# Measuring the first attention block inside the feed-forward, and a longer look-ahead in the scan

## Chip, cores and metric

The kernel runs on 8 cores of one Trainium2 chip. Each core does the whole network for its own two of the 16 sequences; the cores exchange nothing. The metric is the device time of the slowest core in microseconds (us). Three runs of the kernel before took 2910.97, 2912.54 and 3065.39 us; the median is 2912.54. Each core has the engines PE (matrix products), DVE (vector), ACT (activations, scale and bias), POOL (GpSimd) and SP, which only issues transfers; ACT and POOL can issue transfers too. An engine takes its instructions in the order in which the program emits them; semaphores join the engines.

## The reference, cut to what matters

x has 16 sequences of 2048 tokens of 1024 values. Two layers, each with two residual steps of the form x = x + layernorm(f(layernorm(x))):

```python
# layer 0, "scan": rms-norm, u = x W_in + b_in (256), a running state, two products
state = decay * state + u_t
y = states @ W_out.T + b_out + x @ W_skip.T + b_skip ;  out = tokens + y
# layer 0, feed-forward: 8-bit activations, three-valued weights
h = bit_linear(x, w1)                    # 1024 -> 4096
h = silu(depthwise_conv1d(h, conv_w, conv_b))
out = bit_linear(h, w2)                  # 4096 -> 1024
# layer 1, attention over the 16 heads of each token; wq, wk, wv, wo three-valued
q, k, v = bitlinear(x, wq), bitlinear(x, wk), bitlinear(x, wv)
ctx = softmax(q k / 8) v ;  out = bitlinear(ctx, wo)
# layer 1, low-rank feed-forward
out = gelu(x U1 V1 + b1) U2 V2 + b2
```

`weight_quant` needs the mean of |w| over the whole matrix before a weight can be rounded to -1, 0 or 1. `act_quant` needs the largest |x| of a token before it can be rounded to 8 bits. So each weight matrix is read twice (once summed, once rounded), and each token is measured before it is quantised.

## The kernel before, in words

A core has 4096 tokens: 32 tiles of 128 tokens, or 8 windows of 512. Its program is four stages with barriers between them: `build_l0_attn` (the scan), `build_l0_ffn` and `ffn_windows` (feed-forward), `build_l1_attn` with `attention_part`, and `build_l1_tail` (output projection and low-rank feed-forward). `Prog.op` and `Prog.copy` write an instruction or a transfer to an engine's list and give a token; a later `after=[token]` becomes a semaphore wait. The order on each engine is the order of these calls, written out by hand in the loops.

**Scan.** The loop in `build_l0_attn` runs over the tiles. Per tile n it emits, in this order: `norm(n+4)` (ACT, L309), `rescale(n-1)` (ACT, L399), three steps of the weight stream, `stats(n+5)` (DVE L292 to L295, then small work on POOL L298 to L304), `skip(n+1)` (PE, 16 products, two for the bias), `outer(n)` (PE, 4 products), `turn(n+4)` (PE transposes, DVE copy L320), `join(n)` (DVE L376 to L384, reads PSUM), every fourth tile `project` (PE L327, ACT L332, DVE scan L339, ACT L342), `leave(n-2)` (POOL L404, the residual add, then the store on SP), `fetch(n+6)` (the x load, on SP) and `finish(n)` (small POOL work L390 to L394). `fetch(n)` waits for the store of the tile whose buffer it takes, ten tiles back. PSUM for the output has two buffers, so `skip(n+1)` waits for `join(n-1)`.

The weight stream is `TernaryWeights.run`. It takes 512 KB pieces of W1 and W2 through a ring of buffers: a "sum" step is one ACT instruction (L525); a "round" step is an ACT instruction (L530) and two on DVE (L534, L537). After a step it issues the load that takes the step's buffer, here from ACT's queue and waiting for the buffer. In the scan there are 96 steps: 32 sums of W1, 6 of W2, then rounds of W1 in turn with the other 26 sums of W2, then six rounds; rounding starts at tile 12.

**Feed-forward.** `ffn_windows` walks windows k and 32 slots i each. A slot emits `up(k, i)` (PE L767, ACT L773), in window 0 one round step of W2, `silu` of the slot before (ACT L790), `taps` (DVE L779, L782), and for the window before `scale_up` (POOL L854), `round_up` (ACT L862), `settle` (DVE L869) and `down` (PE L879). Every eighth slot ends a tile: `finish` (DVE L891 to L894, small POOL work, ACT L905, POOL L909, store, next residual load). Slots of window 7 also sum the attention weights; in window 8 nothing is left of `up`, and each slot rounds one piece of them, into the space of W1. `h2` holds two windows of activations, `c_h2a` and `c_h2b`; window 6 is the last in `c_h2a`, and its last products run in the first eight slots of window 8.

**Attention.** After the barrier `attention_part` copies masks (SP, four transfers), loads two blocks of 512 tokens (`fetch`, 2 MB each) and runs `quant(0, i)` for 16 steps ahead of its loop: even i below 8 statistics (DVE L1113 to L1116) and centring (POOL L1118), odd i the largest value (DVE L1122), i = 8 the small work on POOL (L1129 to L1142), i = 9 a product for the scales, 10 to 14 quantising (ACT L1160), transposes (PE L1167) and the copy of those (DVE L1171). Then its loop projects, attends and quantises the next block.

Of the kernel before, what the change touches and what calls it, by code (L numbers as in the profile page):

```python
# [26 lines left out]
ROUND = 12582912.0  # L27
# [178 lines left out]
def build_l0_attn(p, stk, com, dram, x_in, x_out, w1, fw):  # L206
# [8 lines left out]
    brow = sb(stk, nc, "a_brow", [1, 4, 1024], F32)  # L215
# [4 lines left out]
        "p (c e) -> p c e", e=1024)  # L220
    rt = [sb(stk, nc, "a_rt%d" % i, [128, 1024], BF16) for i in range(2)]
# [3 lines left out]
    xs = [sb(stk, nc, "a_xs%d" % i, [128, 1024], F32) for i in range(10)]  # L225
    xr = [sb(stk, nc, "a_xr%d" % i, [128, 1024], BF16) for i in range(2)]
    xrT = [sb(stk, nc, "a_xrT%d" % i, [128, 8, 512], BF16) for i in range(2)]
    us = [sb(stk, nc, "a_us%d" % i, [128, 2, 512], F32) for i in range(2)]
    ss = [sb(stk, nc, "a_ss%d" % i, [128, 2, 512], F32) for i in range(2)]
# [3 lines left out]
    pv = [sb(stk, nc, "a_pv%d" % i, [128, 8], F32) for i in range(10)]  # L233
# [31 lines left out]
    for n in range(4, 8):  # L265
# [24 lines left out]
    def stats(n):  # L290
        bs, v, x = bst[n % 2], pv[n % 10], xs[n % 10]
# [3 lines left out]
        t = p.op("vector", lambda E: E.bn_aggr(v[:, 0:2], bs[:]), after=[t, t_t.get(n - 10)])  # L295
# [4 lines left out]
            after=[t, t_t.get(n - 10)], sig=False)  # L300
# [6 lines left out]
    def norm(n):  # L307
        v, x, t = pv[n % 10], xs[n % 10], small_t[n]
# [93 lines left out]
    def leave(n):  # L402
        x, y = xs[n % 10], tt[n % 3]
# [27 lines left out]
    for i in range(2):  # L431
# [3 lines left out]
            for buf in (st_in, st_out) for i in range(2)]  # L435
    steps = [("sum", 0, n) for n in range(32)] + [("sum", 1, n) for n in range(6)]
    for n in range(32):
        steps += [("round", 0, n)] + ([("sum", 1, n + 6)] if n < 26 else [])
    stream = fw.run(steps, ring, [t_wi, t_wi, t_wt, t_wt], [b[:] for b in rt],
                    [b[:] for b in scr], t_wk, "scalar")  # L440
    project(0)
    skip(0)
    stats(4)
    for n in range(NT + 3):
        if n + 4 < NT:
            norm(n + 4)
# [49 lines left out]
class TernaryWeights:  # L496

    def __init__(self, p, stk, com, pref, sources):
# [7 lines left out]
        self.parts = [[] for _ in range(nw)]  # L506
        self.rs_t, self.done = [None] * nw, [{} for _ in range(nw)]

    def run(self, steps, ring, ring_free, rt, scr, out_free, queue="sync"):
        p, R = self.p, len(ring)  # L510
        load, emptied, rt_free, scr_t = {}, {}, [None, None], [None, None]

        def fetch(j):
            _, w, n = steps[j]
            load[j] = p.copy(queue, "%s_w%d" % (self.pref, j % R), ring[j % R], self.src[w][n],
# [1259 lines left out]
```

How the kernel before makes its waits and increments, by code:

```python
        def run(E, waits=waits, build=build, sig=sig, amt=amt):  # L76
            for sname, v in waits:
                E.wait_ge(self.sems[sname], v)
            ins = build(E)
            if amt and ins is not None:
                ins.then_inc(self.sems[sig], amt)
            elif amt:
                E.sem_inc(self.sems[sig], amt)
# [25 lines left out]
        def run(E, need=sorted(need.items()), build=build, sig=sig, name=name):  # L109
            at_start = need if eng == "tensor" else need[:-1]
            for sname, v in at_start:
                E.wait_ge(self.sems[sname], v)
            ins = build(E)
            if need and eng != "tensor":
                ins.wait_op(self.sems[need[-1][0]], need[-1][1], "sem-ge")
            if sig:
                ins.then_inc(self.sems[name], 1)
# [13 lines left out]
        def run(E, need=sorted(need.items()), slot=slot):  # L131
            for sname, v in need:
                E.wait_ge(self.sems[sname], v)
            E.dma_start(out=out, in_=in_).then_inc(self.sems[slot], 16)
# [5 lines left out]
        def run(E, toks=[t for t in toks if t is not None]):  # L140
            seen = {}
            for sname, v in toks:
                if seen.get(sname, -1) < v:
                    seen[sname] = v
            for sname, v in sorted(seen.items()):
                E.wait_ge(self.sems[sname], v)
```

## Time and profile before

| what | value |
|---|---|
| median of 3 runs | 2912.54 us |
| profiled execution, its own time | 2911.17 us |
| span of its slowest core (core 3) | 2909.5 us |
| spans of the 8 cores | 2891.4 to 2909.5 us |
| busy share of the span | PE 74%, DVE 66%, ACT 56%, POOL 41% |
| stages on core 3 | scan to 485 us, feed-forward 498 to 1747, attention from 1753, tail from 2327 |

One execution is taken by the hardware profiler; the trace is of core 3. Times count from the span's start. A stage table gives, for each stretch, the busy time and number of instructions of each engine, the granted clock of PE as a share of 2.4 GHz (0.50 is 1.2 GHz), the busy share of the 16 DMA engines and what they moved. A chain of waits follows the work back from the last instruction, at each step to what released it. In a table of groups, the time behind the bar is the idle time of that engine just before these instructions, with what ended it.

### The profile page before, as it was taken

The page shows a single profiled execution, that of the slowest core. Times are in us where ns is not written, and L with a number is a line of the kernel's source. Part 1 is how long each engine was busy: PE and PEld are TensorE (multiplying, and loading weights), DVE is VectorE, ACT ScalarE, POOL GpSimd, SP SyncE. Part 2 cuts the span into 40 slices and gives each one's busy share as a digit, 9 for nine tenths or more (in the row PEclk, how much of TensorE's full clock was granted, in tenths as well). Part 3 has the DMA queues.
Part 4 walks back from the last instruction along what each step waited for, and adds up shares of the span by engine and source line. Part 5 has one row for each costly group of instructions (what it writes and reads, how often), then busy time and mean ns, then how long its engine had stood idle before and what let it go on. Part 6 is the DMA issues. An engine that isn't in the chain of part 4 may idle for free.

```text
span 2909.5 us, 34254 instructions; the slowest of 8 cores (2891.4 to 2909.5 us)
## 1 busy us (share of the span) xinstructions
PE 2149.2 (74%) x11460; PEld 1012.8 (35%) x11460; DVE 1916.0 (66%) x3275; ACT 1626.4 (56%) x2462; POOL 1193.5 (41%) x1431
## 2 busy tenths in 40 slices
PE   2565543456989889989889761888889748888886
PEld 1222221122434344444333320345545414333332
DVE  3445554689888878888867772577777645666653
ACT  2554443355646555565558550477777736666664
POOL 4333333302554646465545442222221044555544
PEclk9777766688999999999999885999999769999998
DMA  5765554331101111111035443344443392232111
GB/s 171 219 209 181 181 181 138 133 123 44 59 30 59 37 58 37 58 51 37 29 123 177 160 141 102 64 92 99 101 96 74 87 231 87 73 108 92 69 44 72
DMA packets 155703, 300.29 MB, mean 103 GB/s; under 512 B 77534, under 2 KB 83678, under 8 KB 155532
## 3 DMA queue, kind: packets, MB, share of 16 engines
q1 hardware_dynamic: 128312, 219.44, 24.7%
q10 hardware_dynamic: 21236, 73.42, 8.0%
q0 software_dynamic: 5984, 5.24, 1.3%
q8 instruction: 95, 1.56, 0.2%
q14 instruction: 76, 0.62, 0.1%
HBM read 227.29 MB, written 75.50 MB: 104 GB/s over the span
## 4 chain that ended last, share of the span: by engine, by line
PE 32%; DVE 30%; POOL 13%; ACT 12%; issue 6%; DMA 5%; SPq 1%; ACTq 0%; POOLq 0%
PE c_psH L767 8%; PE b_psP L1189 5%; PE c_psO L879 5%; DVE c_cv L782 3%; DVE c_cv L779 3%; POOL b_xs L1118 2%; PE f_psO L1446 2%; DMA a_xs<-x 2%; DVE c_w L537 2%; POOL a_xs L404 2%; PE b_psP L1210 2%; ACT c_cv L773 2%; PE f_psH L1534 1%; PE f_psQ L1547 1%; DVE c_mxb L811 1%
## 5 line engine op out<-in xcount | busy, mean ns | idle before, releaser
L767 PE MATMUL c_psH<-c_xqT,c_w 128*128 128x512 bf16 x2048 | 529.8, 406 | 130.8 <-DVE c_cv L782 129.7
L767 PEld LDWEIGHTS c_psH<-c_xqT,c_w 128*128 128x128 fp8e4 x2048 | 203.6, 102 | 402.9 <-issue 208.8
L779 DVE SCALAR_TENSOR_TENSOR c_cv<-c_psH,c_cw,c_cv 128x510 f32<-128x510 f32 x256 | 189.1, 739 | 158.1 <-ACT c_cv L773 157.3
L773 ACT ACTIVATE c_cv<-c_psH,c_cw 128x512 f32<-128x512 f32 x256 | 174.4, 681 | 204.1 <-PE c_psH L767 202.8
L879 PE MATMUL c_psO<-c_w,c_h2b 128*128 128x512 fp8e4 x1024 | 251.6, 394 | 24.1 <-DVE c_h2b L869 24.1
L879 PE MATMUL c_psO<-c_w,c_h2a 128*128 128x512 fp8e4 x1024 | 246.5, 385 | 0.0
L1250 ACT ACTIVATE b_pr<-b_psS,b_nb,b_scl 128x128 bf16<-128x128 f32 x512 | 192.5, 465 | 92.6 <-DVE b_nb L1246 91.9
L1189 PE MATMUL b_psP<-b_xqT,c_w 128*128 128x512 bf16 x1024 | 235.6, 384 | 4.8 <-DVE b_qg L1200 3.1
L1539 ACT ACTIVATE f_hs<-f_psH,f_b 128x512 bf16<-128x512 f32 x256 | 168.1, 684 | 116.9 <-PE f_psH L1534 116.8
L1118 POOL TENSOR_SCALAR b_xs<-b_xs,b_mv 128x1024 f32<-128x1024 f32 x32 | 91.0, 2844 | 320.6 <-DVE b_mv L1116 315.8
L862 ACT ACTIVATE c_ur<-c_uf,cmagic 128x512 f16<-128x512 f32 x256 | 180.2, 712 | 41.4 <-POOL c_uf L854 22.5
L782 DVE SCALAR_TENSOR_TENSOR c_cv<-c_psH,c_cw,c_cv 128x510 f32<-128x510 f32 x256 | 191.6, 748 | 9.1
L854 POOL TENSOR_TENSOR c_uf<-c_h2b,c_s2rep 128x512 f32<-128x512 bf16 x128 | 163.3, 1298 | 16.9 <-ACT c_ur L862 16.3
L854 POOL TENSOR_TENSOR c_uf<-c_h2a,c_s2rep 128x512 f32<-128x512 bf16 x128 | 155.6, 1235 | 30.9 <-ACT c_ur L862 28.5
L1534 PE MATMUL f_psH<-f_pT,f_v 128*128 128x512 bf16 x512 | 155.6, 387 | 8.9 <-ACT f_hs L1539 8.6
L718 POOL TENSOR_SCALAR c_xs<-c_xs,c_mv 128x1024 f32<-128x1024 f32 x32 | 92.4, 2889 | 165.7 <-DVE c_mv L715 165.7
L879 PEld LDWEIGHTS c_psO<-c_w,c_h2b 128*128 128x128 bf16 x1024 | 102.9, 101 | 159.1 <-issue 48.7
L1547 PE MATMUL f_psQ<-f_hs,c_w 128*128 128x512 bf16 x512 | 152.4, 385 | 0.7 <-ACT f_hs L1539 0.7
L879 PEld LDWEIGHTS c_psO<-c_w,c_h2a 128*128 128x128 bf16 x1024 | 102.0, 100 | 125.8 <-issue 10.0
L354 PE MATMUL a_psY<-a_wsk,a_xrT 128*128 128x512 bf16 x512 | 145.7, 435 | 0.0
L896 POOL TENSOR_SCALAR c_pv<-c_pv,c_qs 128x1 f32<-128x1 f32 x32 | 31.1, 972 | 278.9 <-DVE c_pv L894 278.4
L1446 PE MATMUL f_psO<-c_w 128*128 128x512 fp8e4 x512 | 130.8, 404 | 18.0 <-DVE f_ob L1575 8.8
(284 smaller groups left out, 4564.9 us busy)
## 6 DMA issues: line engine op xcount, KB each, us to landing
a_stout<-c_w1t ACTq DMA_DIRECT2D x33, 512.0 KB, 4.4
a_xs<-x SPq DMA_DIRECT2D x32, 512.0 KB, 4.7
x<-a_xs SPq DMA_DIRECT2D x32, 512.0 KB, 2.9
c_xs<-x SPq DMA_DIRECT2D x32, 512.0 KB, 3.3
c_xr<-x SPq DMA_DIRECT2D x32, 512.0 KB, 3.4
c_h2b<-c_w2t ACTq DMA_DIRECT2D x32, 512.0 KB, 3.4
x<-c_xr SPq DMA_DIRECT2D x32, 512.0 KB, 2.6
b_xs<-x SPq DMA_DIRECT2D x8, 2048.0 KB, 10.5
```

Of the source, the lines that this page charges most:

```text
L767: t = p.op("tensor", lambda E, c=c: E.matmul(h[:], w1[:, c, 128 * i:128 * (i + 1)], xqT[b][:, c, :], start=(c == 0), stop=(c == 7)), after ...
L773: conv_t[(k, i)] = p.op("scalar", lambda E: E.activation(a[:], h[:], AF.Identity, scale=cw[:, 1, i:i + 1]), after=[t, t_const, silu_t.get( ...
L779: t = p.op("vector", lambda E: E.scalar_tensor_tensor(a[:, 1:511], h[:, 0:510], cw[:, 0, i:i + 1], a[:, 1:511], ALU.mult, ALU.add), after= ...
L782: t = p.op("vector", lambda E: E.scalar_tensor_tensor(a[:, 1:511], h[:, 2:512], cw[:, 2, i:i + 1], a[:, 1:511], ALU.mult, ALU.add), after=[t])
L854: u_t[(k, n)] = p.op("gpsimd", lambda E: E.tensor_tensor(uf[gl % 4][:], h2[b][:, c:c + 4, 128 * s:128 * (s + 1)], s2rep[:, 128 * s:128 * ( ...
L862: r_t[gl] = p.op("scalar", lambda E: E.activation(ur[gl % 2][:], uf[gl % 4][:], AF.Identity, bias=com.cmagic[:]), after=[u_t[(k, n)], int_ ...
L879: t = p.op("tensor", lambda E, c=c, half=half: E.matmul(o[:, 512 * half:512 * (half + 1)], h2[b][:, c, 128 * s:128 * (s + 1)], w2[:, c, 51 ...
L1189: t = p.op("tensor", lambda E, nm=nm, c=c, bk=bk: E.matmul(psP[bk][:], tern[nm][:, c, 128 * j:128 * (j + 1)], xqT[b][:, c, :], start=(c == ...
L1250: e = p.op("scalar", lambda E, j=j: E.activation(pr[q % 6][:, j, :], psS[q % 2][:, j, :], AF.Exp, bias=nb4[q % 4][:, j:j + 1], scale=sc[k ...
L1446: t = p.op("tensor", lambda E, c=c: E.matmul(psO[:, 512 * half:512 * (half + 1)], cqT[n % 2][:, c, :], wo[:, c, 512 * half:512 * (half + 1 ...
L1534: t = p.op("tensor", lambda E, c=c: E.matmul(psH[b][:], v1[:, c, 128 * i:128 * (i + 1)], pT[k % 2][:, c, :], start=(c == 0), stop=(c == 1) ...
L1547: t = p.op("tensor", lambda E, c=c: E.matmul(psQ[:, c, :], u2[:, i, 128 * c:128 * (c + 1)], hs[g % 8][:], start=(i == 0), stop=(i == 31)), ...
```

## The change

It has three parts.

- *Scan.* Everything ahead of the join moves one tile earlier (`norm`, `turn`, `stats` at n+5, n+5, n+6), x has 12 buffers instead of 10, the x load is issued three iterations before its statistics, `project` comes one tile earlier and `skip` always at its usual place. Stores go from SP's queue to ACT's, one iteration after their residual add. Two staging buffers are added to the weight ring (six now). The row buffer of the biases goes (`tt` takes its place), and the scan's working buffers lie in the space of `c_h2a`.
- *Weight stream.* `run` is split in `read` (ACT) and `settle` (DVE and the next load), and `settle` follows `read` by `lag` steps: 2 in the scan, 1 in the feed-forward. Its loads are all issued from SP.
- *Border.* `c_h2a` is allocated once for all stages. `AttnFront` holds the attention's two x blocks in it. In window 8 the blocks are loaded at slot 8, and `quant(0, 0..8)` runs at slots 14, 16, to 30. Attention starts at `quant(0, 9)`, after one small POOL product (`group_scale`). The tail's ring of eight context tiles is in the same space.

The diff, cut:

```diff
-    brow = sb(stk, nc, "a_brow", [1, 4, 1024], F32)
+    more = [sb(stk, nc, "a_wst%d" % i, [128, 1024], F32) for i in range(2)]
-    xs = [sb(stk, nc, "a_xs%d" % i, [128, 1024], F32) for i in range(10)]
+    xs = [sb(stk, nc, "a_xs%d" % i, [128, 1024], F32) for i in range(12)]
...
+    area = shared[:].rearrange("p c t -> p (c t)")
...
     def leave(n):
...
-        store[n] = p.copy("sync", "a_y%d" % (n % 10), y_t[n], x[:], after=[t])
+    def put(n):
+        x, t = xs[n % 12], fin_t[n]
+        store[n] = p.copy("scalar", "a_y%d" % (n % 12), y_t[n], x[:], after=[t])
...
-    stream = fw.run(steps, ring, [t_wi, t_wi, t_wt, t_wt], [b[:] for b in rt],
-                    [b[:] for b in scr], t_wk, "scalar")
+    stream = fw.run(steps, ring, ring_free, [b[:] for b in rt],
+                    [b[:] for b in scr], t_wk, 2)
     project(0)
     skip(0)
+    for n in range(8, 12):
+        fetch(n)
     stats(4)
-    for n in range(NT + 3):
-        if n + 4 < NT:
-            norm(n + 4)
+    norm(4)
+    turn(4)
+    stats(5)
+    for n in range(NT + 4):
+        if n + 5 < NT:
+            norm(n + 5)
         if 1 <= n <= NT:
             rescale(n - 1)
+        if 3 <= n < NT + 3:
+            put(n - 3)
+            if n + 9 < NT:
+                fetch(n + 9)
...
-        if n + 5 < NT:
-            stats(n + 5)
-        if n + 1 < NT and (n + 1) % 4 != 0:
+        if n + 6 < NT:
+            stats(n + 6)
+        if n + 1 < NT:
             skip(n + 1)
         if n < NT:
             outer(n)
-        if n + 4 < NT:
-            turn(n + 4)
+        if n + 5 < NT:
+            turn(n + 5)
         if n < NT:
             join(n)
-        if n + 4 < NT and n % 4 == 3:
+        if n + 2 < NT and n % 4 == 2:
             project(n // 4 + 1)
-            skip(n + 1)
         if 2 <= n < NT + 2:
             leave(n - 2)
-            if n + 6 < NT:
-                fetch(n + 6)
...
+        def read(j):
...
+                read_t[j] = p.op("scalar", lambda E: E.activation(
                     st, st, AF.Identity, bias=self.com.cround[:],
                     scale=self.rscale[:, w:w + 1]), after=[load[j], self.rs_t[w]])
+        def settle(j):
+            kind, w, n = steps[j]
+            st, r = ring[j % R], n % 2
+            emptied[j] = read_t[j]
+            if kind == "round":
+                emptied[j] = t = p.op("vector", lambda E: E.tensor_scalar(
+                    rt[r], st, -ROUND, 1.0, ALU.add, ALU.min),
+                    after=[read_t[j], rt_free[r]] + out_free)
+                rt_free[r] = self.done[w][n] = p.op("vector", lambda E: E.tensor_scalar(
+                    self.dst[w][n], rt[r], -1.0, None, ALU.max, saturate=False),
                     after=[t] + out_free)
             if j + R < len(steps):
                 fetch(j + R)
+        for j in range(len(steps) + lag):
+            if j >= lag:
+                settle(j - lag)
+            if j < len(steps):
+                read(j)
             yield
...
-    stream = fw.run([("round", 1, n) for n in range(32)], ring, [None] * 6, rt, None, [],
-                    "scalar")
+    stream = fw.run([("round", 1, n) for n in range(32)], ring, [None] * 6, rt, None, [], 1)
...
+            if (k, i) in ((1, 0), (NWIN + 1, 0)):
+                next(stream, None)
+            if k == NWIN and i == 8:
+                need = [store[n] for n in range(8)] + [down_t[(k - 2, 3, 7)]]
+                front.fetch(0, need)
+                front.fetch(1, need)
+            if k == NWIN and 14 <= i < 32 and i % 2 == 0:
+                front.quant(0, (i - 14) // 2)
...
+class AttnFront:
...
+        area = shared[:].rearrange("p c t -> p (c t)").bitcast(F32)
+        self.xs = [area[:, 4096 * i:4096 * (i + 1)].rearrange("p (s d) -> p s d", s=4)
+                   for i in range(2)]
...
+    def fetch(self, k, need=()):
+        self.x_in_t[k] = self.p.copy("sync", "b_x%d" % (k % 2), self.xs[k % 2], self.x_t[k],
+                                     after=list(need) + [self.z_t.get(4 * (k - 2) + 3)])
...
+    def group_scale(k):
+        am2, g = sm[k % 2][:, 9, :], "gpsimd"
+        t2 = small_t[(k, 9)]
+        small_t[k] = p.op(g, lambda E: E.tensor_tensor(
+            ogs[:], og[:].unsqueeze(1).broadcast_to([128, 4, 16]),
+            am2.unsqueeze(2).broadcast_to([128, 4, 16]), ALU.mult),
+            after=[t2, scale_t.get(k - 1)])
...
-    fetch(0)
-    fetch(1)
-    for i in range(16):
+    group_scale(0)
+    for i in range(9, 16):
         quant(0, i)
...
-    cs = [sb(stk, nc, "o_cs%d" % i, [128, 1024], F32) for i in range(NCS)]
+    cs = [front.xs[i // 4][:, i % 4, :] for i in range(NCS)]
```

## Rows read from the trace of the kernel before

**Rows 1.** Stages: length, busy us of PE, PEld, DVE, ACT, POOL (count); clock, DMA share, GB/s

```profile
66.00:217.00 151.00, 92.54 (x430) 41.75 (x427) 69.35 (x120) 80.48 (x114) 54.67 (x93) 0.79 0.70 217
217.00:485.00 268.00, 140.22 (x584) 59.77 (x584) 138.48 (x224) 117.63 (x133) 89.79 (x137) 0.73 0.53 172
...
531.00:703.00 172.00, 98.97 (x580) 42.68 (x580) 138.24 (x214) 91.63 (x109) 22.47 (x25) 0.79 0.34 114
...
1633.00:1747.00 114.00, 75.46 (x310) 31.02 (x308) 89.49 (x114) 63.66 (x70) 64.78 (x59) 0.84 0.48 168
```

**Rows 2.** Timeline, DVE's joins of tiles 0, 12 and 31 of the scan (start, us)

```profile
69.47 1.52 DVE L376 SCALAR_TENSOR_TENSOR a_tt<-a_xs,a_pv,a_psY 128x512 f32<-128x512 f32 x2
...
217.29 1.52 DVE L376 SCALAR_TENSOR_TENSOR a_tt<-a_xs,a_pv,a_psY 128x512 f32<-128x512 f32 x2
...
484.81 1.52 DVE L376 SCALAR_TENSOR_TENSOR a_tt<-a_xs,a_pv,a_psY 128x512 f32<-128x512 f32 x2
```

**Rows 3.** Chain of waits in order of time (start, us, what), scan, summing tiles

```profile
115.18 9.16 DMA a_xs<-x
```

**Rows 4.** The same chain, scan, rounding tiles

```profile
344.36 0.70 DVE a_rt L534
...
348.95 2.31 POOL a_xs L404
352.62 1.24 ACT a_tt L399
353.86 1.14 ACT a_stout L530
355.03 0.70 DVE a_rt L534
```

**Rows 5.** Stage table for one rounding tile on DVE, and for its join alone

```profile
344.30:350.80 6.50, 1.83 (x11) 0.80 (x9) 6.24 (x11) 2.42 (x4) 3.25 (x5) 0.82 0.75 229
...
347.60:350.80 3.20, 1.44 (x4) 0.59 (x5) 3.07 (x6) 1.24 (x1) 3.01 (x4) 0.64 0.65 216
```

**Rows 6.** Timeline, PE, first and last instruction of two bursts [idle before]

```profile
118.12 0.38 PE L350 MATMUL a_psY<-a_b,a_ones 96*128 96x512 bf16 x1 [2.31 <-DVE a_tt L376]
...
122.88 0.61 PE L316 MATMUL a_psT<-ident,a_xr 128*128 128x128 bf16 x8
128.03 0.59 PE L350 MATMUL a_psY<-a_b,a_ones 96*128 96x512 bf16 x1 [4.55 <-DVE a_tt L376]
...
135.44 0.61 PE L316 MATMUL a_psT<-ident,a_xr 128*128 128x128 bf16 x8
```

**Rows 7.** DMA issues, 66 to 217 us: count, KB each, median us to landing

```profile
a_stout<-c_w1t ACTq DMA_DIRECT2D x18, 512.0 KB, 5.8
...
x<-a_xs SPq DMA_DIRECT2D x10, 512.0 KB, 3.7
```

**Rows 8.** Groups of instructions, 531 to 703 us: busy us, mean ns, idle before them

```profile
L790 ACT ACTIVATE c_h2a<-c_cv,c_cb,c_mwc 128x510 bf16<-128x510 f32 x32 | 26.0, 813 | 36.7 <-DVE c_h2b L534 33.2 <-DVE c_w L537 2.3 <-DVE c_cv L782 1.0
...
L534 DVE TENSOR_SCALAR c_h2b<-c_h2b 128x1024 bf16<-128x1024 f32 x32 | 22.0, 688 | 29.3 <-ACT c_h2b L530 29.3
```

**Rows 9.** Groups of instructions, 1633 to 1747 us

```profile
L534 DVE TENSOR_SCALAR c_xq<-c_xqT 128x1024 bf16<-128x1024 f32 x8 | 11.0, 1375 | 16.2 <-ACT c_xqT L530 16.2
```

**Rows 10.** Chain of waits, border to the second attention

```profile
1753.52 0.87 SPq L134
...
1760.99 14.37 DMA b_xs<-x
...
1802.69 1.25 ACT b_zt L1160
```

**Rows 11.** Stage table for the measuring of the first block

```profile
1775.30:1798.10 22.80, 0.00 (x0) 0.00 (x0) 10.58 (x16) 0.00 (x0) 11.39 (x5) 0.50 0.16 65
```

**Rows 12.** Timeline, POOL centring beside a DVE rounding, first window

```profile
568.53 3.17 POOL L718 TENSOR_SCALAR c_xs<-c_xs,c_mv 128x1024 f32<-128x1024 f32 x1 [7.20 <-DVE c_mv L715]
569.02 1.49 DVE L537 TENSOR_SCALAR c_w<-c_h2b 128x1024 fp8e4<-128x1024 bf16 x1
```

More of the change, by code:

```diff
@@ L247, in fetch @@
     def fetch(n):
-        x_ld[n] = p.copy("sync", "a_x%d" % (n % 10), xs[n % 10][:], x_t[n],
-                         after=[store.get(n - 10)])
+        x_ld[n] = p.copy("sync", "a_x%d" % (n % 12), xs[n % 12][:], x_t[n],
+                         after=[store.get(n - 12)])
     fetch(0)
@@ L434, in build_l0_attn @@
     ring = [buf[:].rearrange("p c f -> p (c f)")[:, 1024 * i:1024 * (i + 1)]
-            for buf in (st_in, st_out) for i in range(2)]
+            for buf in (st_in, st_out) for i in range(2)] + [b[:] for b in more]
+    ring_free = [t_wi, t_wi, t_wt, t_wt] + [None] * 2
     steps = [("sum", 0, n) for n in range(32)] + [("sum", 1, n) for n in range(6)]
@@ L506, in __init__, with run @@
         self.parts = [[] for _ in range(nw)]
+        self.mean_t = [None] * nw
         self.rs_t, self.done = [None] * nw, [{} for _ in range(nw)]
-    def run(self, steps, ring, ring_free, rt, scr, out_free, queue="sync"):
+    def run(self, steps, ring, ring_free, rt, scr, out_free, lag):
         p, R = self.p, len(ring)
-        load, emptied, rt_free, scr_t = {}, {}, [None, None], [None, None]
+        load, read_t, emptied, rt_free, scr_t = {}, {}, {}, [None, None], [None, None]
         def fetch(j):
@@ L514, in fetch @@
             _, w, n = steps[j]
-            load[j] = p.copy(queue, "%s_w%d" % (self.pref, j % R), ring[j % R], self.src[w][n],
+            load[j] = p.copy("sync", "%s_w%d" % (self.pref, j % R), ring[j % R], self.src[w][n],
                              after=[emptied[j - R] if j >= R else ring_free[j % R]])
-        for j in range(min(R, len(steps))):
-            fetch(j)
-        for j, (kind, w, n) in enumerate(steps):
-            st = ring[j % R]
+        def read(j):
+            kind, w, n = steps[j]
+            st, sl = ring[j % R], j % 2
@@ L541, in run @@
                 fetch(j + R)
+        for j in range(min(R, len(steps))):
+            fetch(j)
+        for j in range(len(steps) + lag):
[3 more added lines that the diff above has]
+                read(j)
             yield
@@ L557, in mean, with build_l0_ffn @@
         return read
-def build_l0_ffn(p, stk, com, dram, w1, fw, aw, x_in, x_out):
+def build_l0_ffn(p, stk, com, dram, w1, fw, aw, shared, front, x_in, x_out):
     nc = p.nc
@@ L575, in ffn_windows @@
     NT = 4 * NWIN
-    h2 = [sb(stk, nc, "c_h2%s" % "ab"[i], [128, 32, 512], BF16) for i in range(2)]
+    h2 = [shared, sb(stk, nc, "c_h2b", [128, 32, 512], BF16)]
     xs = [sb(stk, nc, "c_xs%d" % i, [128, 1024], F32) for i in range(4)]
@@ L1130, in quant @@
                 u, var, 1.0 + 1e-6, 1e-11, ALU.mult, ALU.add),
[L1131 removed]
+                after=[small_t[(k, s, "am")] for s in range(4)] + [z_t.get(4 * (k - 2) + 3), self.cqk_t, aw.mean_t[2]])
             t = p.op(g, lambda E: E.tensor_tensor(rsc, u, com.expo[:, 0, :], ALU.pow), after=[t])
@@ L1739, in build_fused_prog @@
         s1 = stk.enter_context(contextlib.ExitStack())
-        build_l0_ffn(p, s1, com, dc, w1, fw, aw, x1, x2)
+        build_l0_ffn(p, s1, com, dc, w1, fw, aw, shared, front, x1, x2)
         s1.close()
```

271 lines of the change are left out of this document (138 added, 133 removed).

## The prediction

> **What bounds the kernel now.** I read the stage table first. In the scan stage (66 to 485 us) no engine is full: over 217 to 485 DVE works 138.5 of 268 us, PE 140.2, ACT 117.6, POOL 89.8, and the DMA engines 0.53 [rows 1]. So a loop of hand-overs sets the pace, not an engine. The joins give it: tile 0 at 69.5, tile 12 at 217.3, tile 31 at 484.8 us, so 12.3 us a tile while the feed-forward weights are only summed, and 14.1 us once they are rounded [rows 2].
>
> The chain of waits names the two loops. While summing, the x load lies on it: it runs from 115.2 to 124.3 [rows 3], and DVE's statistics of that tile start as it lands. That load is issued one tile before it is needed, behind POOL's residual add of the tile that frees the buffer. While rounding: DVE rounding (344.4), statistics, POOL's residual add (349.0) and small work, ACT's rescale (352.6), ACT's weight read (353.9), DVE rounding again (355.0) [rows 4]. One loop is 10.7 us there; tiles with two roundings or a projection take longer.
>
> Then the first feed-forward window: 172 us, of which DVE works 138.2 [rows 1]. DVE waits 29.3 us for the rounding read of ACT (L530), and ACT's silu waits 33.2 us for DVE's L534 [rows 8], because the next weight load is issued from ACT's queue and waits there for the buffer that L534 empties. The two engines take turns. In the last window DVE works 89.5 of 114 us [rows 1] and stands 16.2 us at the first rounding after a finished tile [rows 9].
>
> Last the border to the second attention. After the barrier SP issues four mask copies from 1753.5, then the first 2 MB block, which takes 14.4 us from 1761.0; DVE and POOL measure it, and ACT's first quantising starts at 1802.7 [rows 10]. PE has almost nothing in these 49 us.
>
> **The change part by part.** The profiled execution took 2911.17 us, 1.67 above its span of 2909.5 and 1.4 below the median of the runs shown; all sums are against it.
>
> *Scan, summing tiles.* The x load of tile n+9 is now issued three iterations before its statistics, so the 9.2 us leave the chain. Next late is PE's burst: the skip product waits for the join two tiles back, then come outer product and transposes; 5.4 us at the full clock (118.12 to 123.5), 8.0 us where PE stood 4.55 us before and starts at half clock (128.03 to 136.05) [rows 6]. With copy and join around it that is 7.6 or 10.2 us a tile (next paragraph). The floor of the transfers: four tiles move 20 x 0.524 = 10.5 MB; 217 GB/s is a share of 0.70 [rows 1], so full engines would move 310 GB/s, 33.8 us, 8.5 a tile. Bounds: 8.5 and today's 12.3. I take 10.0, between them and near the burst that starts at half clock: 147.8 - 12 x 10.0 = 28 us saved.
>
> *Scan, rounding tiles.* Weights are read by ACT two steps ahead of DVE's rounding. Three steps go to a tile, so DVE's third piece in a tile still waits for the first read in the same tile; as rounding and summing alternate, that bites in every second tile. From the end of a tile's small work on POOL: rescale 1.24, a store issue of some 0.4 (estimate; now in ACT's queue), weight read 1.14 to 1.24 [rows 4], then DVE's rounding, statistics, copy and join, 6.24 us busy in one stretch of 6.5 [rows 5], then POOL's small work 1.36 (351.26 to 352.62 in [rows 4]): 10.6 us. The tiles between don't wait for ACT; there PE sets the pace: the skip product may start when the join has read PSUM, 1.5 us into its 3.1 [rows 2, 5], so 2.9 us before the end of the small work; then the burst 8.0, copy and join 3.7 (0.6 an estimate for the copy), small work 1.36: 10.2 us from half clock, 7.6 with the 5.4 us burst. PE stands over 4 us in the waiting tiles, so I take 10.2. The projection, now issued one tile earlier, adds about 1 us in four tiles (estimate). Average 10.6: 267.5 - 19 x 10.6 = 66 us saved. Bounds 9.1 (full clock) and 12.1 (rival one).
>
> Queues of this part. The store goes to ACT; it waits for a residual add that POOL finished before the small work for which the rescale ahead of it waits anyway, so nothing is added (if it were late: its 2.3 us at most, a tile). The weight loads go to SP, behind the x load, which waits for the store to land (3.7 us median); they take 5.8 us [rows 7] and are issued four steps, over one tile, before their read. Hidden while a tile is longer than about 10 us; else ACT's reads wait for them.
>
> *First feed-forward window.* With a lag of one, DVE rounds what ACT read a slot earlier, and ACT issues no weight load. The 29.3 us go; what remains is DVE's own 138.2 us and the other small waits (33.8 idle in all). I take 27 us saved, about 7 us of idle left. Bounds: 34 (all idle gone) and 5, if PE at a low clock (0.79 here) is late next.
>
> *Last window.* Added to DVE, all on its path: four tiles' statistics and maxima, 10.6 us, and to POOL 11.4 us of centring [rows 11]. POOL beside DVE costs DVE something: while POOL centred a tile for 3.17 us, L537 took 1.49 us [rows 12], against some 0.69 for an operation of its size without company (L534, [rows 8]): 0.8 each, 3 us for four. POOL's scaling of the next pieces now queues behind centring that waits for DVE: 0 to 6, I take 3. Two loads of 2 MB enter SP's queue at slot 8; they wait for window 6's last product, emitted a slot earlier, and behind them stand weight loads, and stores and residual loads of the last tiles: 4.2 MB at 168 GB/s for a share of 0.48 [rows 1], so 350 GB/s full, 12 us, in front of weight loads that have eight slots of lead (114/32 x 8, some 28 us); DVE's wait for the block 0 to 12, I take 3. The lag fills the waits after finished tiles with one rounding each: of 16.2 us I take half, 8 (0 to 16). Sum 10.6 + 3 + 3 + 3 - 8 = 12 us lost; ends 0 and 30.
>
> The Trainium skill's page "SBUF — State Buffer", section "Who interferes with whom", says that a DVE operation in a two-port mode and a GpSimd operation exclude each other for the whole instruction. By that rule each of the four centrings would hold up a rounding for up to 2.85 us, 11 us instead of 3, and the time would be 2763. The row just named shows 0.8 us lost in 3.17, so I keep 3.
>
> *The border.* First load and measuring leave it: the quantising needs one POOL product after the barrier and starts near 1754.0 (estimate: 0.5 us after SP's first issue) instead of 1802.7. Six memsets and the masks stay; the memsets now lie ahead of the first DVE copy, for which I allow 1 us. 47 us saved; the masks (issued until 1761) are first needed a window later, by the scores, and are hidden by the first block's projections; if not, they cost the 7.5 us of their issue.
>
> *At nothing:* the bias row in other buffers (same POOL instructions at the start), more buffers, the shared space (window 6's activations are dead by then; the tail's ring uses it after a barrier), skip products in the usual place.
>
> Sum: -28 - 66 - 27 + 12 - 47 = -156; 2911 - 156 = **2755 us**.
>
> **The rivals.**
>
> One: the transfers of the scan stay at the rate that they have now. For it: landing 5.8 us and a share of 0.70 already while summing. Against: only 0.53 while rounding, so the transfers, not the engines, would have to have set the 12.3 us. At 217 GB/s four tiles take 48.3 us, 12.1 a tile: savings 3 and 38 instead of 28 and 66, so 2808.
>
> Two: in the feed-forward DVE is the bound anyway and the lag gives nothing: first window 5 saved instead of 27, last window 8 more lost: 2785. For it: 80% busy DVE; against: the waits are named and are for ACT.
>
> Three, slower: SP's single queue. Store landing, x load and weight loads stand one behind the other, ACT stands for its weights, and issues the next store only after that. Store 3.7, issues 0.8, weight landing 5.8, three reads 3.7, norm and rescale 2.5, issue 0.4: 16.9 us a tile, 32 tiles 541 instead of the 32 x 13.4 = 429 now, 112 lost against 62 saved elsewhere: 2961. It decides if weights are read in the tile in which they are issued; the four steps of lead speak against it.
>
> Four: the scan is paced as planned but the first block arrives late or collides: last window 30 lost: 2773, inside the main case.
>
> **How the numbers follow.** Main case 0.64 (own range 2700 to 2790), rival one 0.19, two 0.12, three 0.05. The low end takes 8.5 us for summing tiles (46 saved) and 9.1 for rounding ones (94), 34 in the first window, 0 lost in the last: 2690; I give 2695. The high end is rival one with 15 saved in the first window and 25 lost in the last: 2833. A measurement of this kernel tells about 2% from no change, 58 us: below 2853 is faster. Nearly all of the first three cases lies there: faster 0.91, same 0.06 (their upper tails, a part of rival three), slower 0.03.
>
> **What would show it.** Joins 10 and 10.6 us apart; no x load in the chain of the scan; DMA share near 0.8 there; in the first window L534 without a wait for ACT and a length near 145 us; a last window near 126 us; ACT's first quantising within 2 us after the barrier. Wrong would be: weight reads (L525, L530) waiting for DMA in the scan, joins over 12 us apart, or a last window over 145.

## The result, and the profile after

The changed kernel takes 2771.64 us, median of 4 runs (2769.51 to 2774.12), the kernel before 2912.18 beside it: a ratio of 0.9519, 95% interval 0.9500 to 0.9538. 2755 was predicted. The profiled execution has a span of 2769.7 us on its slowest core, 5; before it was 2909.5 on core 3.

The stage table of after answers to [rows 1]: the scan's summing tiles, its rounding tiles, the first feed-forward window, the last one, the border.

```profile
78.00:199.00 121.00, 87.77 (x410) 39.20 (x410) 67.38 (x118) 74.48 (x111) 55.69 (x95) 0.87 0.71 230
199.00:397.00 198.00, 133.21 (x576) 57.12 (x576) 134.60 (x217) 112.21 (x133) 96.92 (x128) 0.85 0.68 229
435.00:594.00 159.00, 100.90 (x614) 45.68 (x615) 142.87 (x225) 97.36 (x115) 25.14 (x28) 0.79 0.41 136
1529.00:1651.00 122.00, 79.05 (x302) 31.13 (x300) 89.22 (x124) 60.55 (x68) 79.48 (x71) 0.82 0.50 183
1651.00:1662.00 11.00, 0.00 (x0) 0.00 (x0) 1.02 (x10) 0.64 (x2) 4.16 (x6) 0.50 0.13 50
```

The same work in less time: DVE's 134.6 us of rounding tiles fill 198 us instead of 268. The joins of tiles 0, 12 and 31 (timeline of DVE, [rows 2]) give 10.1 and 10.4 us a tile; 10.0 and 10.6 were predicted.

```profile
77.74 1.52 DVE L378 SCALAR_TENSOR_TENSOR a_tt<-a_xs,a_pv,a_psY 128x512 f32<-128x512 f32 x2
...
198.80 1.52 DVE L378 SCALAR_TENSOR_TENSOR a_tt<-a_xs,a_pv,a_psY 128x512 f32<-128x512 f32 x2
...
396.98 1.52 DVE L378 SCALAR_TENSOR_TENSOR a_tt<-a_xs,a_pv,a_psY 128x512 f32<-128x512 f32 x2
```

But the first join is 8.3 us later than the 69.47 before. And the chain of waits in the scan has a new entry in place of the x load of [rows 3]:

```profile
118.33 4.68 DMA x<-a_xs
...
124.50 14.04 DMA a_stout<-c_w1t
...
138.63 1.15 ACT a_scr L535 x2
```

ACT issues a store; the next x load in SP's queue waits until it has landed; the weight loads stand behind that load; ACT then waits for its weights. Here the store needs 4.7 us, the weights 14.0, and the joins are 13.0 us apart (134.38 to 147.42). It happens once more, at 160.28 (14.4 us). From 78 to 199 us ACT's summing reads (L535) wait 26.3 us for weight loads; the two longest groups are these (waits: us in total, times, longest):

```profile
ACT a_scr L535 <- DMA a_wst<-c_w1t: 12.1, 2, 8.8
...
ACT a_scr L535 <- DMA a_stin<-c_w1t: 8.0, 4, 3.6
```

Groups of the first window (446 to 592 us) beside [rows 8]: the waits of 33.2 and 29.3 us are gone.

```profile
L813 ACT ACTIVATE c_h2a<-c_cv,c_cb,c_mwc 128x510 bf16<-128x510 f32 x32 | 25.8, 805 | 4.1 <-DVE c_cv L805 3.8
...
L549 DVE TENSOR_SCALAR c_h2b<-c_h2b 128x1024 bf16<-128x1024 f32 x32 | 21.8, 682 | 0.0
```

Groups of the last window (1529 to 1651) beside [rows 9]: the wait of 16.2 us is 4.6 now, but a new one stands at DVE's L892, the last step on a scaled piece, and POOL stands at its centring.

```profile
L892 DVE TENSOR_SCALAR c_h2b<-c_ur 128x512 bf16<-128x512 f16 x32 | 14.8, 470 | 24.2 <-ACT c_ur L885 24.2
...
L1083 POOL TENSOR_SCALAR c_h2a<-c_h2a,b_mv 128x1024 f32<-128x1024 f32 x4 | 12.7, 3162 | 24.6 <-DVE b_mv L1081 24.6
...
L549 DVE TENSOR_SCALAR c_xq<-c_xqT 128x1024 bf16<-128x1024 f32 x8 | 9.5, 1188 | 4.6 <-ACT c_xqT L540 4.6
...
L1078 DVE BATCH_NORM_STATS2 b_bst<-c_h2a 128x6 f32<-128x512 f32 x4 | 2.8, 688 | 0.0
```

The chain at the border, beside [rows 10]: the last residual add, its store, one POOL product, the first quantising.

```profile
1651.33 2.35 POOL c_xr L932
1653.74 2.64 DMA x<-c_xr
...
1661.28 0.30 POOL b_ogs L1195
1661.61 1.25 ACT b_zt L1222
```

From such starts on the two slowest cores, stage by stage (before to after):

| stretch | before | after | difference | predicted |
|---|---|---|---|---|
| start to join of tile 0 | 69.5 | 77.7 | +8.3 | 0 |
| join 0 to join 12 (summing) | 147.8 | 121.1 | -26.8 | -28 |
| join 12 to join 31 (rounding) | 267.5 | 198.2 | -69.3 | -66 |
| join 31 to the feed-forward's first quantising | 35.5 | 38.0 | +2.4 | 0 |
| first window, to window 0's replication (PE L866) | 184.0 | 158.8 | -25.2 | -27 |
| windows between | 932.9 | 934.8 | +1.9 | 0 |
| last window, to the last residual add | 107.8 | 122.8 | +15.0 | +12 |
| border, to the attention's first quantising | 57.6 | 10.3 | -47.3 | -47 |
| attention and tail | 1106.8 | 1108.1 | +1.3 | 0 |

In some runs, the profiles of e4, e6 and e10 among them, the cores of one die have a lower granted clock (0.88), so that a median over such runs can be longer than the stages explain; feed-forward numbers of these three are from a core of the other die.

### The profile page after: what moved, and what is told of

It reads as the page before. It is cut to its first block, busy times and chain, and to the rows that moved or that the text cites. A ratio compares the mean times of both kernels' runs of the same rounds, so it can differ in the third digit from the quotient of the medians.

```text
span 2769.7 us, 34388 instructions; the slowest of 8 cores (2749.7 to 2769.7 us)
## 1 busy us (share of the span) xinstructions
PE 2140.3 (77%) x11460; PEld 1009.6 (36%) x11460; DVE 1907.6 (69%) x3275; ACT 1616.8 (58%) x2462; POOL 1208.9 (44%) x1431
## 4 chain that ended last, share of the span: by engine, by line
PE 36%; DVE 32%; POOL 12%; ACT 10%; issue 6%; DMA 4%; ACTq 1%; SPq 0%; POOLq 0%; DVEq 0%
PE c_psH L790 8%; PE c_psO L902 5%; PE b_psP L1251 5%; DVE c_cv L805 3%; DVE c_cv L802 3%; POOL c_h2a L1083 3%; PE f_psO L1507 2%; PE a_psY L356 2%; DVE c_w L552 2%; PE b_psP L1272 2%; PE f_psH L1595 2%; ACT c_cv L796 1%; PE f_psQ L1608 1%; DVE c_mxb L834 1%; DVE c_mnb L834 1%
## 5 line engine op out<-in xcount | busy, mean ns | idle before, releaser
L1083 POOL TENSOR_SCALAR c_h2a<-c_h2a,b_mv 128x1024 f32<-128x1024 f32 x32 | 92.3, 2884 | 313.5 <-DVE b_mv L1081 313.5
L902 PEld LDWEIGHTS c_psO<-c_w,c_h2b 128*128 128x128 bf16 x1024 | 103.4, 102 | 171.9 <-issue 64.3
L356 PE MATMUL a_psY<-a_wsk,c_h2a 128*128 128x512 bf16 x512 | 144.1, 432 | 0.0
## 6 DMA issues: line engine op xcount, KB each, us to landing
c_h2a<-x SPq DMA_DIRECT2D x8, 2048.0 KB, 10.2
```

The lines of the kernel that those rows point to most:

```text
L356: t = p.op("tensor", lambda E, c=c, cols=cols: E.matmul(psY[n % 2][:, cols], xrT[k % 2][:, c, 128 * s:128 * (s + 1)], wsk[:, c, cols], sta ...
L902: t = p.op("tensor", lambda E, c=c, half=half: E.matmul(o[:, 512 * half:512 * (half + 1)], h2[b][:, c, 128 * s:128 * (s + 1)], w2[:, c, 51 ...
```

## The experiments

All are edits of the changed kernel. Stages are read from each profile by the same starts: scan stages as medians of the 8 cores, since the cores differ by up to 8 us there; the others on the slowest core. Each experiment was given a theory and a rival before it ran; its text stands ahead of its result. Undoing one part at a time in the scan gives this (us):

| kernel | tile 0 at | tiles 0-6 | 6-12 | 12-31 |
|---|---|---|---|---|
| before | 70.7 | 65.8 | 77.0 | 267.5 |
| after | 77.3 | 53.8 | 65.2 | 196.7 |
| e12: loads and order as before | 71.9 | 55.8 | 72.5 | 212.2 |
| e6: loads as before | 77.3 | 56.1 | 68.6 | 199.2 |
| e9: order as before | 72.2 | 54.7 | 65.2 | 194.2 |
| e5: no lag | 76.8 | 53.2 | 58.6 | 240.9 |
| e1: x load a tile later | 77.0 | 53.4 | 57.2 | 195.6 |

**e6: the loads of before.**

```diff
-                    [b[:] for b in scr], t_wk, 2)
+                    [b[:] for b in scr], t_wk, 2, "scalar")
...
-        if 3 <= n < NT + 3:
-            put(n - 3)
-            if n + 9 < NT:
-                fetch(n + 9)
...
             leave(n - 2)
+            put(n - 2)
+            if 5 <= n < NT - 7:
+                fetch(n + 7)
```

(`put` issues from SP's queue here.)

> In the scan the x load is issued one tile ahead of its statistics again, in SP's queue behind the store of the tile just finished, and the weight loads are issued from ACT's queue; the lag of two and the computing order stay. Theory (the x load on the chain made 12.3 us of a summing tile): tile 0 to 12 goes from 121 back to 140 to 150 us and the load stands in the chain again; tile 12 to 31 goes from 198 to 205 to 225: 2798 to 2828. Rival (the computing one tile further ahead, or the lag, made the gain): tile 0 to 12 at most 126, tile 12 to 31 at most 204, the whole below 2783.

Tiles 0 to 12 take 124.6 us and tiles 12 to 31 199.2, as the rival had it. The x load is back on the chain, and DVE waits for it (waits, first of before, 69 to 217 us, then of e6, 78 to 201 us on core 4; after has no such wait from 78 to 199):

```profile
DVE a_bst L292 <- DMA a_xs<-x: 45.4, 9, 8.3
...
DVE a_bst L294 <- DMA a_xs<-x: 31.9, 7, 6.3
```

but that loop (residual add, load, statistics, small work) now turns in 10 to 12 us, and other work fills the time. The time, 2781.33 us, ratio 0.9535 (0.9483 to 0.9588), can't be told from after's.

**e9: the computing order of before.** `norm` and `turn` at n+4, `stats` at n+5, no tile worked ahead of the loop, and

```diff
-        if n + 2 < NT and n % 4 == 2:
+        if n + 4 < NT and n % 4 == 3:
             project(n // 4 + 1)
+            skip(n + 1)
```

> The scan computes in the order of before (statistics five tiles ahead, norm and transposes four, the projection after the fourth tile's join with the next skip product behind it); its loads, stores, queues, twelve buffers and the lag of two stay as changed. Theory one (the order made the gain of the summing tiles): tile 0 to 12 goes from 121 back to 135 to 148 us, with PE waiting some 24 us for the transposes' copies before the projections; tile 12 to 31 from 198 to 215 or more. Theory two (either the loads or the order alone makes it): tile 0 to 12 at most 126, tile 12 to 31 at most 206. In both, tile 0's join comes some 4 us earlier than at 77.7, by the tile that is no longer worked ahead.

Theory two holds: the two stretches take 119.9 and 194.2 us, no worse than after (ratio 0.9517, 0.9404 to 0.9630). Tile 0's join comes 5.1 us earlier.

**e12: both as before** (the edits of e6 and e9, with `fetch(n + 6)`, which is one tile ahead in this order).

> Both are undone at once in the scan: the loads of before (x load one tile ahead of its statistics, behind the store in SP's queue; weight loads in ACT's queue) and the computing order of before; only the lag of two, six weight buffers and twelve x buffers stay. Theory (loads and order stand in for each other: each alone takes two of before's 12.3 us off a summing tile): tile 0 to 12 takes 140 to 150 us, tile 12 to 31 from 205 to 225. Rival (the buffers or the lag made the summing tiles faster, and neither loads nor order): tile 0 to 12 stays at 121 to 126, tile 12 to 31 at most 206.

Neither holds whole: tiles 0 to 12 take 128.5 us, between the two, and tiles 12 to 31, as the theory had it, 212.2. The time is 2792.66 us, ratio 0.9607 (0.9575 to 0.9640). The six-tile columns say why. Tiles 0 to 6 stay fast in every variant: twelve x tiles are loaded ahead of the loop and not eight (x has two buffers more). Before, DVE's first wait for an x load in the loop ends at 97.93 us, ahead of the join of tile 3; in e12 at 137.78, behind the join of tile 6 (timelines of DVE, before and e12):

```profile
97.93 0.69 DVE L292 BATCH_NORM_STATS2 a_bst<-a_xs 128x6 f32<-128x512 f32 x1 [8.34 <-DMA a_xs<-x]
...
137.78 0.69 DVE L294 BATCH_NORM_STATS2 a_bst<-a_xs 128x6 f32<-128x512 f32 x1 [6.49 <-DMA a_xs<-x]
```

Only then does the x load set the pace again, and tiles 6 to 12 cost 72.5 us against 65.2, 12.1 a tile (waits, 70 to 216 us):

```profile
DVE a_bst L294 <- DMA a_xs<-x: 23.2, 6, 7.7
```

So loads and order do stand in for each other, but together they are worth 8 of the 23 us of the summing tiles (128.5 to 120.3) and 15.5 of the 71 of the rounding ones. The other 15 of the summing tiles (143.5 to 128.5) came with what e12 keeps: buffers, the loads ahead of the loop, and the lag. In e5, without the lag, the summing tiles are no slower, so the lag is not what made them faster beside the new loads and order; it was not taken out of e12 itself.

**e5: no lag in the scan.** `settle(j)` directly behind `read(j)`:

```diff
+            if lag == 0:
+                settle(j)
             yield
```

> In the scan a weight piece is rounded (and its buffer reloaded) in the step in which ACT reads it, without the lag of two; look-ahead and queues stay. Theory (the lag carries the rounding tiles): tile 0 to 12 stays near 121 us, within 6; tile 12 to 31, now 198 us, takes 225 or more (11.9 a tile), since DVE waits for ACT's read in each rounding step: 2797 or more. Rival (the loads' place carries them: further ahead, and out of ACT's queue): tile 12 to 31 stays below 208, the whole within 10 us of 2771.6.

The theory holds: tiles 12 to 31 take 240.9 us, 44 of the 71 us are gone; the time is 2809.55 us, ratio 0.9643 (0.9610 to 0.9676). DVE waits for ACT's reads in all three pairs of buffers (waits, 190 to 431 us), 92.6 us; before it waited 115.0 (217 to 485) and after 31.8 (199 to 397). The lines are of before, after and e5:

```profile
DVE a_rt L534 <- ACT a_stin L530: 59.3, 15, 5.9
...
DVE a_rt L534 <- ACT a_stout L530: 55.7, 14, 5.9
...
DVE a_rt L549 <- ACT a_stin L540: 29.2, 9, 3.2
...
DVE a_rt L549 <- ACT a_stout L540: 2.6, 1, 2.6
...
DVE a_rt L549 <- ACT a_wst L540: 45.4, 9, 5.3
DVE a_rt L549 <- ACT a_stin L540: 37.4, 9, 4.3
...
DVE a_rt L549 <- ACT a_stout L540: 9.8, 9, 3.8
```

The summing tiles were expected within 6 us of 121 and took 111.3, 9 less than after's 120.3. Without the lag each weight load is issued two steps earlier, and ACT's summing reads wait 6.7 us for weights (77 to 190 us) instead of 26.3. So in the summing tiles the lag costs 9 us, and in the rounding ones it gives 44.

**e1: the x load a tile later.**

```diff
-            if n + 9 < NT:
-                fetch(n + 9)
+            if n > 3 and n + 8 < NT:
+                fetch(n + 8)
```

> The load of tile n+8, not n+9, stands beside the store of tile n-3, so that it waits for a store issued one tile earlier. Theory (one queue, one behind the other): in the changed kernel the x load waits 4.7 to 7.3 us for the store issued just before it, the weight loads stand behind it, and tiles 6 to 7 and 10 to 11 take 13.0 and 14.4 us for that. Then those two gaps shrink to about 9.5, ACT's waits for weight loads while summing fall from 22.8 us to under 6, tile 0 to tile 12 takes 112 to 115 us instead of 121, and the whole 6 to 10 us less (near 2763). Rival (the transfers' own rate sets these gaps, DMA share 0.70 while summing): the joins stay 10.1 us apart and the time within 3 us of 2771.6.

The theory holds on every core: tiles 6 to 12 take 55.8 to 57.6 us instead of 61.8 to 69.5, and the gaps are gone: on the slowest core the joins of tiles 0 to 11 are 7.7 to 10.0 us apart, and ACT's summing reads wait 1.7 us for weights. Tiles 0 to 12 take 110.7 us, a little less than expected and no more than without the lag (e5, 111.3): the lag cost its 9 us only while the weight loads stood behind a waiting x load. The stage table of it (78 to 188 us):

```profile
78.00:188.00 110.00, 85.19 (x410) 38.64 (x410) 66.52 (x117) 76.24 (x112) 57.58 (x95) 0.91 0.85 256
```

PE's 410 instructions are those of after's 121 us; the transfers run at a share of 0.85, so after's 0.71 was no limit of theirs. Its profiled span is 2758.1; but the interval of its ratio (2766.83 us, 0.9505, 0.9493 to 0.9518) overlaps with after's, so the gain is shown for the stage and not for the whole. It also puts e6 in another light: after's loads carry this loss with them and e6's don't. Against e1 the loads of before cost 14 us of the summing tiles (124.6 to 110.7), where against after they seemed to cost 4.

**e3 and e4: the first window, lag and queue apart.** e3 has no lag in the feed-forward (the 1 at the end of the three calls of `run` is 0), with the loads on SP; e4 has the lag, with W2's loads on ACT's queue:

```diff
-    stream = fw.run([("round", 1, n) for n in range(32)], ring, [None] * 6, rt, None, [], 1)
+    stream = fw.run([("round", 1, n) for n in range(32)], ring, [None] * 6, rt, None, [], 1, "scalar")
```

> In the feed-forward (first and last windows) DVE rounds a piece in the slot in which ACT reads it, without a lag; the loads stay in SP's queue, the scan keeps its lag of two. Theory one (the lag is what ended the turns): DVE waits about 25 us for ACT's reads again in the first window, which takes 20 to 25 us more (from 158.8 to about 181), the last window 0 to 8 more: 2792 to 2804. Theory two (the loads' move out of ACT's queue ended them): the first window stays within 5 us of 158.8, the whole below 2780.

> In the first feed-forward window the weight loads are issued from ACT's queue again, the lag of one stays. Theory one (the lag is what ended the turns): the buffer that a load waits for was emptied a slot before, so ACT hardly stands; only the 32 issues, some 0.4 us each, are added to ACT, which has 50 us to spare in that window: 0 to 5 us more, 2772 to 2777. Theory two (the loads' move out of ACT's queue ended them): the window is back near 180 us, the whole near 2792.

e3: first window 171.9 us, last 127.5 (+4.7); the whole is 2809.85 us, ratio 0.9632 (0.9584 to 0.9680), and its two shortest runs, 2790.63 and 2792.45, are what the stages give. Neither theory had 13 us. DVE's wait for ACT's read (groups, 446 to 605 us) is back with 16.9 us, not with 29.3:

```profile
L549 DVE TENSOR_SCALAR c_h2b<-c_h2b 128x1024 bf16<-128x1024 f32 x32 | 22.8, 713 | 16.9 <-ACT c_h2b L540 16.9
```

e4: the first window takes 163.4 us, 4.6 more, as theory one had it. ACT stands as long as before (groups, 448 to 597 us, core 6), but DVE no longer stands for it:

```profile
L540 ACT ACTIVATE c_h2b<-c_h2b,cround,c_rscale 128x1024 f32<-128x1024 f32 x31 | 38.4, 1238 | 34.1 <-DVE c_h2b L549 32.4 <-DVE c_w L552 1.1 <-issue 0.5
...
L549 DVE TENSOR_SCALAR c_h2b<-c_h2b 128x1024 bf16<-128x1024 f32 x32 | 22.2, 693 | 0.0
```

Of the 25 us the lag alone gives 20.6 (184.0 to 163.4), the loads' move alone 12.1 (184.0 to 171.9), both 25.2: either half breaks the taking of turns, the lag better. e4's time was 2794.64 (ratio 0.9586, 0.9547 to 0.9625), more than its stages explain; its two shortest runs, 2776.47 and 2778.14, fit them.

**e2: the border undone.** The loads and steps leave window 8, and behind the barrier:

```diff
-    group_scale(0)
-    for i in range(9, 16):
+    front.fetch(0)
+    front.fetch(1)
+    for i in range(16):
         quant(0, i)
```

> The first two blocks are loaded and the first is measured after the barrier again; the rest of the change stays. Theory (the two terms are both the measuring): the border grows by 47 us, from 10.3 back to some 57, and the last window shrinks from 122 us by the 15 that it lost and by what the lag gave there (up to 8), to 99 to 107: the whole is 24 to 32 us longer, 2796 to 2804. Rival (the last window's 15 us come from the lag or the queues, not from the measuring): it stays at 120 or more, and the whole is 45 to 47 us longer, 2817 to 2819.

The first theory holds: the border takes 55.2 us, the last window 106.1, the profiled span is 28.9 longer; the time is 2805.66 us, ratio 0.9645 (0.9621 to 0.9668). So measuring costs the last window 16.7 us, and gives back 45 at the border.

**e7, e11: what the 16.7 us are.** e7 issues each centring one slot after its statistics, on POOL; e11 does so on ACT:

```diff
+            if k == NWIN and 15 <= i < 28 and i % 4 == 3:
+                front.centre((i - 15) // 4)
...
+        self.small_t[(0, s)] = self.p.op("scalar", lambda E: E.activation(
+            xw[:, s, :], xw[:, s, :], AF.Identity, bias=s_[:, 10, s:s + 1], scale=1.0), after=[self.neg])
```

> In the last window each centring on POOL is issued one slot after its statistics, behind the scaling of that slot's piece, so that it no longer waits for DVE at the head of POOL's queue. Theory (the centring, waiting at the head, holds up the scaling behind it; DVE then waits 24.2 us for ACT's rounded piece): POOL's wait of 24.6 us for DVE's aggregate falls below 6, DVE's wait falls below 14, the last window goes from 122.8 to 112 to 117 us. Rival (the two engines lock each other out while both work, so only the work counts): the last window stays within 3 us of 122.8.

> The first block's centring is done by ACT (one Identity activation of 128x1024 with the negated mean as bias, a slot after the statistics) and not by POOL; the load of tile n+8 in the scan as in the first experiment. Theory (POOL's four centrings, 3.2 us each, are what the last window lost: DVE waits for the scaled pieces behind them): the last window goes from 122.8 to 108 to 115 us, DVE's wait for ACT's rounded piece from 24.2 to under 12. Rival (the window is bound by the sum of the work on the roundings' chain, the measuring on DVE and the small steps, not by POOL's centring): 118 us or more.

e7: POOL's wait fell from 24.6 to 7.2 us, near the theory's 6, DVE's only from 24.2 to 16.0, the window to 120.9: the rival, as far as the order on POOL goes. The whole, 2770.81 us (ratio 0.9509, 0.9471 to 0.9547), is after's. e11: 117.6, DVE's wait (1509 to 1635 us) 17.3:

```profile
DVE c_h2b L892 <- ACT c_ur L885: 17.3, 7, 5.1
```

Between both expectations. POOL's centring is 5.2 of the 16.7 us. DVE's statistics and maxima would make up the rest (2.8 + 2.7 + 0.8 + 4.8 = 11.1 us of work in after); that is a sum, no run takes them out. With e1's edit in it, e11 is the fastest kernel of this study: 2753.26 us, ratio 0.9435 (0.9359 to 0.9511).

**e8 and e10: the same work at other times.** e8 starts measuring at slot 12 and loads the second block at slot 16. e10 issues the x loads of tiles 8 to 11 in the loop, and `quant(0, 8)` behind the last tile.

```diff
-            if k == NWIN and 14 <= i < 32 and i % 2 == 0:
-                front.quant(0, (i - 14) // 2)
+            if k == NWIN and 12 <= i < 30 and i % 2 == 0:
+                front.quant(0, (i - 12) // 2)
```

(e8; e10 stops the slots at 30, calls `front.quant(0, 8)` behind the loop over the windows, and `fetch(8)` to `fetch(11)` in iteration 0 behind the weight steps.)

> The measuring of the first block starts two slots earlier (12, not 14), its second block is loaded at slot 16, not 8. Theory (the nine small POOL steps at slot 30, 6.6 us, stand ahead of the last tiles' small work and are on the chain there): they are done two slots earlier, beside roundings, and the last window goes from 122.8 to 116 to 119 us. Rival (the block lands 12.8 us after its issue, 13.0 us before the first statistics, so that starting earlier turns into a wait for it): DVE waits for the load 3 us or more, and the window is 122 or longer.

> Two edits in stages that don't touch: the x loads of tiles 8 to 11 are issued in the first tile's iteration and not at the start, and the nine small POOL steps of the first block (6.6 us) are issued behind the last tile's residual add. Theory one (at the start ACT's weight issues stand behind those four loads in the DMA engines, until 26.2 instead of 16.7 us): tile 0's join comes 3 to 4 us earlier, near 74. Rival: it stays within 1 us of 77.7, since only the extra tile worked ahead delays it. Theory two (the small steps are on the chain ahead of a tile's small work): the last window goes from 122.8 to 115 to 118, the border from 10.3 to 12 to 15 us, so 3 to 6 less in all. Rival: POOL has room there, and the border grows by what the window gains or more.

e8: the rival holds, the last window takes 132.9 us (ratio 0.9553, 0.9502 to 0.9604). DVE stands for the block (waits, 1530 to 1663 us), and POOL's centring comes at a worse time for the pieces: ACT waits 38.0 us for them instead of 17.5.

```profile
ACT c_ur L885 <- POOL c_uf L877: 38.0, 9, 11.3
...
DVE b_bst L1079 <- DMA c_h2a<-x: 4.4, 1, 4.4
```

e10, at the start: tile 0 at 75.3, 2.0 earlier, between the expectations. ACT's first work, behind its issues, starts at 19.8 us (core 2) instead of 26.15. At the end: window 122.3, border 14.5. The nine steps lay on the chain with 6.6 us, and taking them away gave 0.5 (0.8 in the medians of the cores): in their place the chain runs through DVE's roundings, which were as late. The border pays 4.2 (ratio 0.9550, 0.9441 to 0.9659).

## Why the prediction was right, and where not

*Summing tiles* (-28, measured -26.8): the sum held, the reason only in part. The x load did leave the chain: DVE's 45.4 us of waits for it are gone. But the text put this down to the load being issued three iterations earlier, and more buffers "at nothing". That step failed: in e12, with the loads and the order of before, 15 of the 23 us stay, and the first six tiles don't wait for x at all, since twelve tiles are loaded ahead of the loop. No run undoes these loads alone, and whether the six weight buffers have a share in the 15 was not tried. For the tiles behind these the new places of the loads count: 14 us between e6 and e1, of which after shows 4. PE's bursts were sized right: 7.7, 9.4 and 10.0 us between joins in e1, where 7.6 and 10.2 were worked out.

*Queues.* "Hidden while a tile is longer than about 10 us; else ACT's reads wait": the summing tiles were put at 10.0 and take 7.7 to 10.0 where nothing else holds them up (e1), so this was to be priced, and it was not. One of the signs of being wrong is there: weight reads that wait for DMA, 26.3 us of them. It is rival three on a small scale, the store's landing, the x load and the weights one behind the other, and costs 8 us of tiles 6 to 12 (65.2 against e1's 57.2) and 10 of tiles 0 to 12. Without it they take 9.2 us each (e1), so the 10.0 was met by luck: an error on either side. The DMA share near 0.8 that was expected isn't there either; it is 0.71 and 0.68, and 0.85 in e1.

*Rounding tiles* (-66, measured -69.3): right, and the lag is the largest part, 44 us (e5). The wait that was foretold for every second tile is there: 9 waits in 19 tiles, 29.2 us.

*First window* (-27, measured -25.2): right, with both of its causes named (e3, e4). The rival in which the lag gives nothing falls: 20.6.

*Last window* (+12, measured +15): the measuring was summed at 10.6 + 3 + 3 + 3 = 19.6 and costs 16.7 (e2). The block came in time (no wait, instead of 3), and DVE's own work of 11.1 and POOL's 5.2 make 16.3. The mis-sized term is the lag, "I take half, 8": it gives 4.7 (e3), and 1.7 where nothing is measured (106.1 in e2, 107.8 before). DVE's wait moved from L549 to L892, behind POOL's pieces; that this is where the rest of the lag's gain went is argued and not shown.

*Border* (-47, measured -47.3): right.

*What the sum had not:* 8.3 us before tile 0. The text counted the more buffers and the moved steps at nothing there; working a tile more ahead of the loop costs 5 (e9), ACT's issues behind four more x loads 2 (e10), which is about all of the 6.6 by which the medians of the cores differ. With 2.4 behind the last join and 3.2 in windows and stages that the change leaves alone, these are 14 of the 17 us between 2755 and 2771.6; the 3.2 are less than the cores of one run differ by (929.4 to 936.4 us in the windows between), so nothing is to be explained there.

## What to carry to other kernels

Undo parts one by one and also two at a time: here the load's place and the computing order each looked worth little alone, and only both together showed what they cover. A part can also look worth little because it brings a loss of its own: mend the loss (e1) before you price the part. When a queue takes on several kinds of transfers, look for the one that waits for another's landing, since everything behind it waits too. A lag between two engines pays where they take turns (44 us) and can cost where it issues the next loads later (9 us in the summing tiles of after, nothing in e1); a piece of the chain isn't worth its length before an experiment says so (6.6 us on the chain, less than 1 gained).

## What the runs showed of the hardware

DVE's roundings took more than twice as long while POOL scaled. In the last window of after (timeline of DVE) the three steps of a slot recur every 4.3 us as long as POOL's scalings run, and every 1.53 us once they stop, 1562.45:

```profile
1557.06 1.65 DVE L549 TENSOR_SCALAR c_zt<-c_xs 128x1024 bf16<-128x1024 f32 x1
1558.74 1.53 DVE L552 TENSOR_SCALAR c_w<-c_zt 128x1024 fp8e4<-128x1024 bf16 x1
1560.19 1.24 DVE L892 TENSOR_SCALAR c_h2b<-c_ur 128x512 bf16<-128x512 f16 x1
1561.36 1.65 DVE L549 TENSOR_SCALAR c_xq<-c_xs 128x1024 bf16<-128x1024 f32 x1
...
1563.85 0.69 DVE L549 TENSOR_SCALAR c_zt<-c_xs 128x1024 bf16<-128x1024 f32 x1
1564.57 0.69 DVE L552 TENSOR_SCALAR c_w<-c_zt 128x1024 fp8e4<-128x1024 bf16 x1
1565.18 0.29 DVE L892 TENSOR_SCALAR c_h2b<-c_ur 128x512 bf16<-128x512 f16 x1
1565.38 0.69 DVE L549 TENSOR_SCALAR c_xq<-c_xs 128x1024 bf16<-128x1024 f32 x1
```

POOL's seven scalings beside them take 9.82 us, 1.40 each. The long centring is another matter: beside one of 3.37 us, a rounding took 1.49 instead of 0.69, the 0.8 that the prediction took from [rows 12]:

```profile
1590.24 3.37 POOL L1083 TENSOR_SCALAR c_h2a<-c_h2a,b_mv 128x1024 f32<-128x1024 f32 x1 [4.70 <-DVE b_mv L1081]
1590.94 1.49 DVE L552 TENSOR_SCALAR c_w<-c_zt 128x1024 fp8e4<-128x1024 bf16 x1
```

The Trainium skill's page "SBUF — State Buffer", section "Who interferes with whom", has a DVE operation in a two-port mode and a GpSimd operation exclude each other for a whole instruction. If this rounding runs in such a mode, which no row says, it would by that rule have waited until the centring's end, 1593.61; it ended at 1592.43, so the trace doesn't agree for this instruction.
